# Start-up of a two-sequence LoRA FFN and mixture-of-experts kernel: one load for x's second half, half-width loads for two LoRA lots, one GpSimd wait more, one lot's split moved ahead

**Trace summary.** The page is one execution under the profiler, slowest core; times in us unless marked ns, Lnnn a source line. Parts: engine busy times, 40 slices in busy tenths (PEclk is TensorE's granted clock), DMA queues, the critical chain, the costliest instruction groups (busy, mean ns, idle before and its releaser), DMA issues.

```text
span 264.2 us, 3639 instructions
## 1 busy us (share of the span) xinstructions
PE 260.6 (99%) x1158; PEld 211.9 (80%) x1158; DVE 173.5 (66%) x287; ACT 175.3 (66%) x281; POOL 165.3 (63%) x198
## 2 busy tenths in 40 slices
PE   8999999999999999999999999999999999999995
PEld 2778888888888788888888888888888888888884
DVE  0783767385997936657594866657856567665665
ACT  2757464558725289888986887676777676775650
POOL 2256998966768978797539999456366366331100
PEclk9999999999999999999999999999999999999999
DMA  6997120201032112201202112202202205000004
GB/s 183 344 373 242 42 79 0 84 1 40 0 124 79 33 46 83 79 16 65 83 0 75 23 65 79 81 0 81 73 9 79 72 10 200 0 0 2 0 1 159
DMA packets 11379, 19.86 MB, mean 75 GB/s; under 512 B 2016, under 2 KB 2400, under 8 KB 11232
## 3 DMA queue, kind: packets, MB, share of 16 engines
q1 hardware_dynamic: 10784, 18.71, 21.6%
q10 hardware_dynamic: 576, 0.92, 1.1%
HBM read 17.53 MB, written 2.10 MB: 74 GB/s over the span
## 4 chain that ended last, share of the span: by engine, by line
PE 99%; DVE 0%; issue 0%
PE hid_ps L776 14%; PE hid_ps L780 14%; PE hid_ps L777 14%; PE out_ps L776 12%; PE out_ps L780 12%; PE out_ps L777 12%; PE out_ps L785 4%; PE out_ps L786 4%; PE out_ps L789 4%; PE hid_ps L1024 3%; PE hid_ps L822 2%; PE hid_ps L786 1%; PE hid_ps L785 1%; PE hid_ps L789 1%; PE hid_ps L973 1%; PE hid_ps L963 1%
## 5 line engine op out<-in xcount | busy, mean ns | idle before, releaser
L422 POOL TENSOR_TENSOR up_lo<-up_raw,up_hi 128x512 fp32r<-128x512 f32 x42 | 54.4, 1316 | 30.1 <-ACT up_hi L590 28.4
L622 ACT ACTIVATE hid_ps<-hid_ps,bias_sb 128x512 f32<-128x512 f32 x64 | 42.2, 659 | 29.1 <-DVE hid_ps L1151 18.0
L776 PE MATMUL hid_ps<-act_hi,up_hi 128*128 128x512 f32 x157 | 61.4, 391 | 0.0
L777 PE MATMUL hid_ps<-act_lo,up_hi 128*128 128x512 f32 x157 | 61.2, 390 | 0.0
L1125 DVE SCALAR_TENSOR_TENSOR hid_lo<-hid_ps,mix,hid_hi 128x512 fp32r<-128x512 f32 x64 | 47.9, 748 | 20.2 <-ACT hid_hi L636 19.7
L780 PE MATMUL hid_ps<-act_hi,up_lo 128*128 128x512 f32 x157 | 61.1, 389 | 0.0
L776 PE MATMUL out_ps<-hid_hi,down_hi 128*128 128x512 f32 x144 | 56.2, 390 | 0.0
L777 PE MATMUL out_ps<-hid_lo,down_hi 128*128 128x512 f32 x144 | 56.1, 389 | 0.0
L780 PE MATMUL out_ps<-hid_hi,down_lo 128*128 128x512 f32 x144 | 56.0, 389 | 0.0
L428 POOL TENSOR_TENSOR down_lo<-down_raw,down_hi 128x512 fp32r<-128x512 f32 x24 | 31.9, 1330 | 33.7 <-ACT down_hi L600 33.7
L636 ACT ACTIVATE hid_hi<-hid_ps,mix 128x512 fp32r<-128x512 f32 x64 | 44.1, 689 | 4.7
(11 more groups left out here) (110 smaller groups left out, 333.2 us busy)
## 6 DMA issues: line engine op xcount, KB each, us to landing
up_raw<-in_w SPq DMA_DIRECT2D x16, 256.0 KB, 2.8
down_raw<-in_w SPq DMA_DIRECT2D x16, 256.0 KB, 2.6
lora_raw<-in_lora SPq DMA_DIRECT2D x10, 256.0 KB, 5.6
down_raw<-in_woT SPq DMA_DIRECT2D x8, 256.0 KB, 3.6
up_raw<-in_wiT SPq DMA_DIRECT2D x7, 256.0 KB, 4.8
outT<-x_sb SPq DMA_DIRECT2D x6, 256.0 KB, 3.2
x_sb<-in_x1T SPq DMA_DIRECT2D x1, 1024.0 KB, 8.7
x_sb<-in_x0bT SPq DMA_DIRECT2D x2, 256.0 KB, 5.3
```

The costliest lines, as they stand in the source:

```text
L422: ins = eng.tensor_tensor(up_lo[:, n, cols], up_raw[:, n, cols], f32(up_hi[:, n, cols]), ALU.subtract)
L622: eng.activation(hid_ps[:, j, :], hid_ps[:, j, :], ACT.Gelu, bias=bias_sb[:, b, k, f:f + 1])\
L776: eng.matmul(out, w_h, a_h, start=start, stop=False, skip_group_check=onto)
L777: eng.matmul(out, w_h, a_l, start=False, stop=False, skip_group_check=onto)
```

**Starting point.**

| what | value |
|---|---|
| time, median of 3 | 266.3 us |
| profiled execution: its own time, its span | 266.01 us, 264.2 us |
| TensorE (PE) busy | 260.6 us, 99% of the span |
| VectorE (DVE), ScalarE (ACT), GpSimd (POOL) busy | 173.5, 175.3, 165.3 us |
| granted clock of TensorE | full speed in all 40 slices |
| chain of waits that ended last | PE 99%, DVE 0%, issue 0% |
| PE busy, 8.00 to 13.58 us | 5.58 of 5.58 us |
| PE busy, 13.58 to 18.18 us | 4.51 of 4.60 us |
| PE busy, each 30 us stretch from 30 to 240 us | 30.00 of 30.00 us |
| PE busy, 240 to 264 us | 21.44 of 24.00 us |
| DMA, 8.00 to 13.58 us | 370 GB/s, share 1.04 |

**Computes.**

```python
def cond(x, ids):          # x [2, 1024, 256]; one expert id per sequence; F = 1024
    h = x @ wi.T + 2 * (x @ common_wi_a.T) @ common_wi_b.T + 2 * (x @ own_wi_a[ids].T) @ own_wi_b[ids].T
    h = relu(h)
    return h @ wo.T + 2 * (h @ common_wo_a.T) @ common_wo_b.T + 2 * (h @ own_wo_a[ids].T) @ own_wo_b[ids].T

def ffn(h):                # router on the mean over the tokens; the top 2 of 8 experts for each sequence
    top_w, top_i = top2(softmax(h.mean(1) @ gate_w))
    return sum(top_w[k] * (gelu(h @ w1[top_i[k]] + b1) @ w2[top_i[k]] + b2) for k in range(2))

out = x + ffn(cond(x, ids))
```

**Modification.**

- The second half of the first sequence's x comes in one load of 4 KB a partition with one semaphore, where it was two loads of 2 KB a partition; ScalarE waits for the one semaphore ahead of both of its copies.
- Of LoRA lots (0, 0) and (0, 2) only the half that is read is loaded: 128 rows of 1 KB in place of 2 KB each.
- GpSimd waits until VectorE has made both low parts of lot (0, 1) before it splits the second up weights (`up_low(1)`).
- ScalarE copies lot (0, 3) right after lot (0, 0), and copies the first down weights ahead of the hidden tile (0, 3); VectorE makes lot (0, 3)'s low parts right after `merge_down(0)`, ahead of hidden tiles (0, 2) and (0, 3).

```diff
+        def made_of(b, lot):
+            made = parts(b, lot)
+            return slice(lot * LOT + made[0] * SW, lot * LOT + (made[-1] + 1) * SW)
...
             def load_lora(b, lot, e):
                 if b:
                     eng.wait_ge(s_llo[0][lot], len(parts(0, lot)))
-                cols = block(lot, LOT)
+                cols = made_of(b, lot)
...
             load_x0(eng, 1)
-            for kd in range(KD):
-                eng.dma_start(x_sb[:, 0, 1, kd, :], x0bT[kd, :, :]).then_inc(s_x0b[kd], 16)
+            eng.dma_start(x_sb[:, 0, 1, :, :], x0bT[:, :, :]).then_inc(s_x0b, 16)
             load_up(eng, 1)
             load_lora(0, 1, e)
             load_lora(0, 0, e)
...
             x0_low(eng, 0, 0)
             x0_low(eng, 1, 1)
+
+            eng.wait_ge(s_llo[0][1], 2)
             up_low(1)
             after((s_up_lo, 1))
             lora_low(0, 0)
...
             def x0b_high(kd):
-                eng.wait_ge(s_x0b[kd], 16)
+                eng.wait_ge(s_x0b, 16)
                 eng.activation(act_hi[:, 0, kd * NT + 1, :], x_sb[:, 0, 1, kd, :], ACT.Copy).then_inc(s_x0hi, 1)
...
             lora_high(0, 0)
+            lora_high(0, 3)
             hid_high(0, 2)
+            down_high(0)
             hid_high(0, 3)
-            down_high(0)
-            lora_high(0, 3)
             lora_high(0, 2)
...
             merge_down(0, out_ps[:, 3, :])
+            lora_low(0, 3)
             hid_low(0, 2)
             hid_low(0, 3)
-            lora_low(0, 3)
...
-        "x0bT": by_partition[0, :, 1].swapaxes(0, 1),
+        "x0bT": by_partition[0, :, 1],
```

More of the change, by code:

```diff
@@ L182, in build @@
         s_x0 = [sem(f"s_x0{kd}") for kd in range(KD)]
-        s_x0b = [sem(f"s_x0b{kd}") for kd in range(KD)]
-        s_x1 = sem("s_x1")
+        s_x0b, s_x1 = sem("s_x0b"), sem("s_x1")
         s_first_rows = sem("s_first_rows")
@@ L570, in lora_high @@
                 to = slice(lot_at(b, lot) + made[0] * SW, lot_at(b, lot) + (made[-1] + 1) * SW)
-                raw = slice(lot * LOT + made[0] * SW, lot * LOT + (made[-1] + 1) * SW)
+                raw = made_of(b, lot)
                 eng.wait_ge(s_lora[b][lot], 16)
```

**Effect.** About level: a run takes 0.32% less time than it did.

| | before | after |
|---|---|---|
| time, median (lowest to highest) | 266.23 us (265.06 to 266.89), 22 runs | 265.29 us (264.72 to 266.29), 22 runs |
| ratio to before, 95% interval | | 0.9968 [0.9958, 0.9978] |
| profiled execution: its own time, its span | 266.01, 264.2 us | 265.36, 263.6 us |
| TensorE busy | 260.6 us, 99% | 259.6 us, 98% |
| bytes read from HBM | 17.53 MB | 17.26 MB |

The change makes the kernel 0.32% faster, 0.85 us (0.59 to 1.12). The forecast was 0.25 us, and 265.29 us lies under the forecast range of 265.6 to 266.8 us.

The account below looks back on a forecast made before the run. The prediction took TensorE, busy 99% of the span, as the bound, so only its pauses in the first 19 us could be won. Sum: 266.3 - 0.25 = 266.05 us, about 266.1 us; range 265.6 to 266.8 us.

Parts of the forecast that it names:

- the late pause: TensorE's pause ahead of the third set's factor product, at 18.18 us instead of 17.93 us; forecast to go, 0.25 us.
- TensorE sets the end, and only its pauses at the start can be won: Whole kernel: TensorE is busy 99% of the span; the change touches the first 19 us, so only pauses there can be won.
- There is one pause, 0.25 us ahead of the third set's factor product, and the new order takes it off: TensorE waits for lot (0, 3), split by 18.04 us; split sooner, the pair ends near 16 us, which gains 0.25 us.
- I find one: In the first 19 us TensorE was said to have a single pause, 0.25 us, ahead of the third set's factor product.
- The held GpSimd split is a cost that fits in the slack: GpSimd's split starts at about 13.05 instead of 12.75 us, ends near 14.4 us; TensorE reads it at 14.75 us.
- The half loads pay nothing by themselves, and the one load of x shifts ScalarE inside the slack: Early loads: 256 KB freed, no gain; x lands around 9.7 us, ScalarE's chain runs some 0.2 us later, inside the slack.
- The strongest way to slower: x lands at 10.1 us or later, ScalarE slides 0.6 us or more, TensorE pauses twice: about 266.9 us; slower by over 0.3%: 0.13.

**Why the gain was larger than predicted.**

The forecast was 0.25 us less, about 266.1 us, all of it from the new order of the splits; the kernel gained 0.85 us and took 265.29 us. The main cause of the measured 0.32% is the GpSimd wait. VectorE makes the low parts of LoRA lot (0, 1) with two subtractions that read two operands from SBUF, and TensorE's first down factor waits for them. Without the wait GpSimd begins its own subtraction, the split of the second up weights, just ahead of the second of the two, which then takes 1.48 us in place of 0.41 us, and TensorE stands 0.67 us. This was so in all four traced kernels without the wait other than the kernel before itself, and in none of the three with it. (In the trace of the kernel before with only the wait added, the split would have come late enough without it too; in the other two the wait did hold it.) The wait put into the kernel before alone gives 0.9979 [0.9962, 0.9995]; the changed kernel without it takes 0.9986 [0.9975, 0.9996] of the time of the kernel before, where with it it takes 0.9968. The new order of the splits gives most of the rest: alone 0.9988 [0.9971, 1.0006], 0.3 us. The interval reaches past 1, but all four traces with the new order lack the late pause. Wait and order without the new loads give 0.9967 [0.9952, 0.9982], all of it. The two pauses add up to 0.67 + 0.26 = 0.93 us, and the change gained 0.85 us (0.59 to 1.12); the changed kernel's own trace has three smaller pauses, of 0.05 to 0.11 us.

The Trainium skill, SBUF — State Buffer, section "Who interferes with whom", says that a VectorE instruction with two SBUF inputs contends with a GpSimd instruction that reads SBUF, and that whoever issues first has the shared ports for the whole instruction while the other blocks. The traces agree where GpSimd came first: its subtraction took 1.29 us, and VectorE's ended 0.28 us behind it; and VectorE's split of a hidden tile, with one of its operands in PSUM, took 0.69 us beside a GpSimd subtraction in the changed kernel (12.91 us beside 12.96 us). In the other order the measured cost is smaller than a full block: in the kernel before GpSimd's split, begun 0.29 us before VectorE's subtraction ended, took 1.45 us, 0.16 us more than 1.29 us.

Point by point:

- *TensorE sets the end, and only its pauses at the start can be won.* Right. In all eight traces the part behind the third set's factor product takes 245.9 to 246.0 us.
- *There is one pause, 0.25 us ahead of the third set's factor product, and the new order takes it off.* The pause and its cure were right: the product follows after 0.45 us, where it was 0.71 us. "I find one" is the step that failed. It was true of the profiled execution of the kernel before, but not of most of its executions, as far as the times tell. There GpSimd began its split 0.56 us after VectorE's pair had begun, just late enough; in the kernels without the wait that were traced it began 0.35 or 0.36 us after, and VectorE's second subtraction comes at 0.45 us. The term of up to 0.67 us was missing from the sum. What shifted GpSimd in that trace is ScalarE's copy of the second up weights, which stands behind its copy of LoRA lot (0, 1). The copy of the lot began 0.69 us after the one ahead of it (10.83 and 11.52 us), and 0.50 us after it in the kernel before with only the new order. A late load of the lot fits this, and is not shown beyond it: the LoRA loads landed 6.3 to 6.7 us after their issue there, and 4.1 to 6.0 us in the four traces with the pause.
- *The held GpSimd split is a cost that fits in the slack.* Its timing was about right (forecast 13.05 to 14.4 us, measured 12.96 to 14.25 us, with TensorE at that place 0.45 us sooner, at 14.30 us, so that it paused there by 0.1 us). As a term its sign was wrong: the wait was entered only as a cost and is the largest gain. The prediction had the clue in hand, a pair of 2.03 us beside GpSimd and of 0.86 us elsewhere, and used it for lot (0, 3) alone.
- *The half loads pay nothing by themselves, and the one load of x shifts ScalarE inside the slack.* Right as to the time: loads alone gave 1.0006 [0.9994, 1.0019]. Not as to the landing: the second half of x had landed by 9.43 us in the changed kernel, with a pause of 0.1 us on TensorE, by 8.34 us with only the GpSimd wait taken out, and with two loads by 8.7 us in one trace and at 10.16 us in another. One execution differs from the next by over 1 us with either form, so these traces don't show what the form is worth.
- *The strongest way to slower* (the single load of x landing at 10.1 us or later and everything behind it late) did not come up in the three traces with the single load, where ScalarE began its copies at 8.34, 8.85 and 9.43 us.

Two candidates that looked good fall: the head start of 0.72 us at TensorE's first real matmul in the two profiles comes from the warm-up's half-rate stretch, which ended at another moment, in matmuls that the change does not touch, and with the warm-up cut from 13 to 10 matmuls the kernel before took 1.0009 [0.9984, 1.0033] of its time, which excludes a gain of 0.3%; and the loads, above. That the kernel before runs into the early pause in most of its executions is inferred, as its own single trace does not show it. The gain of the wait alone and the trace with only the warm-up cut speak for it, and so do its times: the profiled execution took 266.01 us without the early pause, though its first real matmul started almost as late as in any trace (8.01 us, of 7.21 to 8.06 us), and 13 of the 22 executions took longer than 266.1 us.

**What to carry to other kernels.**

One trace is one draw. Where two engines can hold each other up, look at how near their instructions are in it (here a shift of 0.2 us decided over 0.67 us), and price a wait that keeps them apart as a gain too, by a place in the same trace where they did meet. Loads that land sooner give nothing where such a meeting holds the work up behind them: the new loads alone measured 1.0006, with both pauses. Compare spans of work between fixed marks, not starts, so that a warm-up of changing length isn't taken for the effect.

**What the runs showed of the hardware.**

- A 32-partition, 256-column subtraction on VectorE with both operands in SBUF took 0.41 us alone and 1.48 us when GpSimd's 1.29 us subtraction had started 0.09 us before it; it ended 0.28 us after GpSimd's. Where VectorE's had started 0.12 us ahead of GpSimd's (12.63 and 12.75 us in the kernel before), it kept its 0.41 us and GpSimd's took 1.45 us.
- The 13 warm-up matmuls took 5.69 us in one execution and 4.51 us in another of the same instruction sequence: 0.43 us apart (the spacing of the 1.2 GHz level) through all of them, or until about 4 us. The granted clock in the profile reads full speed from the start, so the level is seen in the spacing alone. The Trainium skill, TensorE: Matmul & The Clock Gate, section "What's actually happening", says that the number of matmuls at the lower rate varies from run to run; the traces agree, and the first real matmul starts anywhere from 7.21 to 8.06 us.
- The load of 512 KB for x landed at about 9.4 us in the changed kernel's trace and ahead of 8.34 us in that of the same kernel without the GpSimd wait, with the same queue of loads around it. The LoRA loads in the first 14 us took a median of 4.4 to 6.6 us from issue to landing, by trace.
